# Linear attention of one layer as one program: projections in three fp32r passes, alternating banks for the queries, quotients four units late

**Trace summary.** How to read it: one execution, slowest core, us unless ns; L and a number is a source line. 1 busy time by engine, 2 the same in 40 slices (tenths; PEclk the granted TensorE clock), 3 DMA queues, 4 the chain that set the end, 5 groups by cost and what they waited for, 6 DMA issues and landing times. The chain is left out here.

```text
span 3584.6 us, 32335 instructions
## 1 busy us (share of the span) xinstructions
PE 2857.5 (80%) x12086; PEld 2117.3 (59%) x12086; DVE 1539.8 (43%) x2325; ACT 809.5 (23%) x1117; POOL 259.9 (7%) x251
## 2 busy tenths in 40 slices
PE   4998687989449956999899769995972976928884
PEld 2564355578449934966587535553972536727773
DVE  2214886332425434123227068883126533215554
ACT  1000012020125502211222234442102111014451
POOL 0000000000110020000000033330002200020002
PEclk9999898999569957988799989996985986969996
DMA  4400002120078631100113121103211001066664
GB/s 158 166 14 14 3 17 81 68 96 1 17 255 285 224 96 67 32 18 12 61 62 122 65 85 61 61 30 106 67 54 48 0 1 53 1 182 223 234 214 152
DMA packets 110467, 314.12 MB, mean 88 GB/s; under 512 B 40860, under 2 KB 50741, under 8 KB 101156
## 3 DMA queue, kind: packets, MB, share of 16 engines
q1 hardware_dynamic: 70572, 224.26, 18.1%
q10 hardware_dynamic: 21856, 57.43, 4.3%
q0 software_dynamic: 17920, 30.81, 3.2%
HBM read 215.33 MB, written 97.05 MB: 87 GB/s over the span
## 5 line engine op out<-in xcount | busy, mean ns | idle before, releaser
L2021 PE MATMUL ps<-g_p,g_h 125*128 125x418 f32 x960 | 341.8, 516 | 50.3 <-DMA g_h<-h_projected 50.3
L2021 PEld LDWEIGHTS ps<-g_p,g_h 125*128 125x128 f32 x960 | 182.8, 191 | 207.1 <-issue 156.3
L1043 PE MATMUL ps<-e_wh,e_xh 128*128 128x384 f32 (+1 forms) x600 | 221.0, 368 | 0.5 <-DVE e_wl L1262 0.5
L1043 PE MATMUL ps<-e_wh,e_xl 128*128 128x384 f32 (+1 forms) x600 | 214.7, 358 | 0.0
L1043 PE MATMUL ps<-e_wl,e_xh 128*128 128x384 f32 (+1 forms) x600 | 214.3, 357 | 0.0
L215 PE MATMUL ps<-la_w,normed 128*125 128x384 f32 x480 | 156.6, 490 | 6.7 <-DMA la_w<-in_L_kv 6.7
L1272 DVE TENSOR_TENSOR e_xl<-ps,e_xh 128x768 fp32r<-128x768 f32 x68 | 65.1, 958 | 214.6 <-ACT e_xh L1213 214.6
L1140 PE MATMUL ps<-ident,e_x 128*128 128x128 f32 x408 | 59.1, 284 | 114.1 <-DMA e_x<-expert_rows 114.1
L1043 PE MATMUL ps<-w_hi,h_hi 128*125 128x384 f32 x320 | 114.0, 356 | 42.1 <-DVE w_lo L2609 42.0
L2297 PE MATMUL ps<-g_p,normed 125*128 125x418 f32 x360 | 130.1, 523 | 19.5 <-DVE g_p L2476 19.5
L2112 DVE SCALAR_TENSOR_TENSOR ps<-g_rows,g_logits,normed 125x418 f32<-125x418 f32 x120 | 127.1, 1068 | 33.0 <-DMA g_bias<-in_L_b 15.6
(11 more groups left out here) (413 smaller groups left out, 5825.1 us busy)
## 6 DMA issues: line engine op xcount, KB each, us to landing
e_w<-in_L_experts SPq DMA_DIRECT2D x32, 1152.0 KB, 6.2
e_w<-in_L_experts SPq DMA_DIRECT2D x18, 1536.0 KB, 7.1
e_x<-expert_rows SPq DMA_DIRECT2D x68, 384.0 KB, 5.2
expert_rows<-e_y ACTq DMA_DIRECT2D x68, 384.0 KB, 3.7
expert_rows<-attT ACTq DMA_DIRECT2D x13, 1536.0 KB, 6.6
e_w<-in_L_experts SPq DMA_DIRECT2D x18, 768.0 KB, 5.2
h<-normed SPq DMA_DIRECT2D x48, 209.0 KB, 1.9
h_projected<-gp_h ACTq DMA_DIRECT2D x40, 250.0 KB
```

What stands on the lines that cost most here:

```text
L1043: mm = nc.tensor.matmul(out, lhs[a], rhs[b], start=(start and m == 0), stop=(stop and m == 2))
L2021: mm = nc.tensor.matmul(ps[:, f, 0:CW], h_sb[:, i % 2, t, P * f:P * f + P], pr[:, n % 2, t, :], start=(t == 0), stop=(t == TILES - 1))
```

**Old kernel.**

- median of three runs: 3583.74 us (3577.38 to 3588.89)
- profiled execution: 3586.41 us
- its span: 3584.6 us
- mean granted clock: 0.877
- TensorE busy: 2857.5 us (80%)
- VectorE, ACT, POOL busy: 1539.8, 809.5, 259.9 us

**Computes.**

```python
q, k, v = split(x @ w_qkv)                       # 1250 x 768 each
q = elu(q) + 1;  k = elu(k) + 1
attn = einsum('bhnd,bhmd->bhnm', q, k)
attn = attn / sum(attn, axis=-1, keepdims=True)
out = einsum('bhnm,bhmd->bhnd', attn, v)         # then w_proj
```

**Change tried.** The three blocks become one. All projections use `three_passes`; the nodes are split into `hi` (new tile) and `lo` (`k.lo`), the weights into halves as they come. A single raw buffer holds the weights of one group; its halves lie in two sets of buffers, which borrow space from `att_lo`, and for the queries from the halves of a key group. The cleared rows come from a tile of their own of 768 columns, read four times over. The key sums are products with two columns of ones; VectorE copies one column of them, and multiplies the mask by it (`denb`). Queries use banks 0 to 2 and 3 to 5 in turn, and numerator and denominator of a column group (a unit, 18 in all) banks 6 and 7. Unit v's products stand behind the projection of unit v + 4.

The diff, cut to its core:

```diff
-                for j in range(4):
-                    if j >= 2:
-                        sp.wait_ge(kv_done, TILES * (j - 1))
-                    sp.dma_start(wk[:, j % 2, :, :], w_kv[j]).then_inc(wl[j % 2], 16)
+                for i in range(KV + FC):
+                    if i >= 1:
+                        sp.wait_ge(s["w_split"], i)
+                    src = w_kv[i] if i < KV else w_q[i - KV]
+                    sp.dma_start(weight(i)[0].rearrange("p (f n) -> p f n", f=FC), src).then_inc(s["w_in"], 16)
...
             @block.tensor
+                for j in range(KV):
+                    pe.wait_ge(s["w_split"], j + 1)
+                    for t in range(TILES):
+                        n = j * TILES + t
+                        if n >= 8:
+                            pe.wait_ge(s["kv_out"], n - 7)
+                        for f in range(FC):
+                            if n == 0:
+                                pe.wait_ge(s["split"], f + 1)
+                            mm = three_passes(nc, ps[0:NT, n % 8, 0:HALF], (hi[:, f, tile_cols(t)], lo[:, f, tile_cols(t)]),
+                                              (wh[:, f, :], wr[:, f, :]), f == 0, f == FC - 1)
+                        mm.then_inc(s["kv_done"], 1)
+                for p in range(FC):
+                    pe.wait_ge(s["kv_out"], NKV - 7 + p if p < 3 else NKV)
...
-                        mm = nc.tensor.matmul(ps[:, p, P:2 * P], kv[:, t, P * p:P * p + P], k.ones[0:NT, :],
+                        mm = nc.tensor.matmul(ps[:, p, P:P + 2], kv[0:NT, t, P * p:P * p + P], k.ones[0:NT, 0:2],
...
+                def numden(v):
+                    pe.wait_ge(s["q_out"], v // CH + 1)
+                    if v >= 1:
+                        pe.wait_ge(s["nd_out"], v)
+                    p, c = v // CH, v % CH
+                    nc.tensor.matmul(ps[:, 6, 0:CW], kvb[:, p, :], q[:, p % 2, cols(c)], start=True, stop=True)
+                    nc.tensor.matmul(ps[:, 7, 0:CW], denb[:, p, :], q[:, p % 2, cols(c)], start=True, stop=True)\
+                        .then_inc(s["nd_done"], 1)
+                for u in range(UNITS):
+                    p, c = u // CH, u % CH
...
+                    if c == 0:
+                        pe.wait_ge(s["w_split"], KV + p + 1)
+                    if p < 2:
+                        pe.wait_ge(s["masked"], 2 * (u + 1))
+                    elif c == 0:
+                        pe.wait_ge(s["q_out"], p - 1)
+                    for f in range(FC):
+                        mm = three_passes(nc, ps[:, 3 * (p % 2) + c, 0:CW], (wh[:, f, :], wr[:, f, :]),
+                                          (hi[:, f, cols(c)], lo[:, f, cols(c)]), f == 0, f == FC - 1)
+                    if c == CH - 1:
+                        mm.then_inc(s["q_done"], 1)
+                    if u >= LAG:
+                        numden(u - LAG)
+                for v in range(UNITS - LAG, UNITS):
+                    numden(v)
...
             @block.scalar
+                for f in range(FC):
+                    nc.scalar.activation(hi[:, f, :], k.nT[:, f, :], ACT.Copy).then_inc(s["high"], 1)
+                    if f == 1:
+                        weights_high(0)
+                for n in range(2 * TILES):
+                    if n in (1, TILES + 1):
+                        weights_high(n // TILES + 1)
+...
             @block.vector
+                for f in range(FC):
+                    dve.wait_ge(s["high"], f + 1)
+                    nc.vector.tensor_tensor(lo[:, f, :], k.nT[:, f, :], hi[:, f, :].bitcast(F32), ALU.subtract)
+                    if f == 1:
+                        weights_low(0)
+                for n in range(NKV):
+                    if t == 2 and j + 1 < KV:
+                        weights_low(j + 1)
...
+                for p in range(FC):
+                    nc.vector.tensor_scalar(three(qlow), banks, 0.0, None, ALU.min).then_inc(s["q_low"], 1)
+                    if p >= 1:
+                        numden(CH * p - 2)
+                    dve.wait_ge(s["q_exp"], p + 1)
+                    nc.vector.scalar_tensor_tensor(out=three(q[:, p % 2, :]), in0=banks, scalar=0.0, in1=three(qlow),
+                                                   op0=ALU.max, op1=ALU.add).then_inc(s["q_out"], 1)
+                    if p + 2 < FC:
+                        weights_low(KV + p + 2)
+                    if p >= 1:
+                        numden(CH * p - 1)
+                    numden(CH * p)
```

More of the change, by code:

```diff
@@ L186, in linear_attention_stage @@
     nc, ps = k.nc, k.ps
-    wl = [k.sem(f"la_weights{h}") for h in range(2)]
+    KV = 4
+    NKV = KV * TILES
+    UNITS = FC * CH
+    LAG = 4
+    s = {n: k.sem("la_" + n) for n in (
+        "high", "split", "w_in", "w_high", "w_split", "kv_done", "kv_low", "kv_exp", "kv_out", "state", "sums", "masked",
+        "q_done", "q_low", "q_exp", "q_out", "nd_done", "inverted", "nd_out")}
     cleared, zeroed = k.sem("rows_cleared"), k.sem("la_zeroed")
     blocks = rows_dram.rearrange("(b p) n -> p b n", p=P)
-    kv_done, kv_low, kv_exp, kv_out = k.sem("la_kv_done"), k.sem("la_kv_low"), k.sem("la_kv_exp"), k.sem("la_kv_out")
@@ new lines, in linear_attention_stage @@
+        extra = k.sb("la_w_parts", [P, FC * HALF], F32R, ctx=ctx)
+        with ExitStack() as held:
+            low = k.sb("la_low", [P, 2, HALF], ctx=held)[0:NT]
+        low_parts = k.sb("la_low_parts", [P, D], F32R, ctx=ctx)
+        zeros = k.sb("la_zeros", [P, D], ctx=ctx)
+        ks = k.sb("la_key_sums", [P, FC], ctx=ctx)
+        att = k.att_lo.rearrange("p f n -> p (f n)")
+        W = FC * HALF
+        kv_high = [att[:, 0:W], att[:, W:2 * W]]
+        kv_rest = [att[:, 2 * W:3 * W], extra[:]]
@@ new lines, in _ @@
+                        mm.then_inc(s["kv_done"], 1)
+                for p in range(FC):
+                    pe.wait_ge(s["kv_out"], NKV - 7 + p if p < 3 else NKV)
+                    for t in range(TILES):
+                        nc.tensor.matmul(ps[:, p, 0:P], kv[0:NT, t, P * p:P * p + P], kv[0:NT, t, D + P * p:D + P * p + P],
+                                         start=(t == 0), stop=(t == TILES - 1))
+                    for t in range(TILES):
+                        mm = nc.tensor.matmul(ps[:, p, P:P + 2], kv[0:NT, t, P * p:P * p + P], k.ones[0:NT, 0:2],
+                                              start=(t == 0), stop=(t == TILES - 1))
+                    mm.then_inc(s["state"], 1)
@@ L231, in _ @@
[L231 to L245, removed]
@@ L270, in linear_attention_stage @@
[L270 to L321, removed]
-                            nc.vector.scalar_tensor_tensor(out=q[:, p % 2, :].rearrange("p (c n) -> p c n", c=CH),
-                                                           in0=ps[:, 0:CH, 0:CW], scalar=0.0,
-                                                           in1=qlow[:].rearrange("p (c n) -> p c n", c=CH),
-                                                           op0=ALU.max, op1=ALU.add).then_inc(q_out, 1)
[L326 to L331, removed]
-                                nc.vector.reciprocal(rec[:, n % 2, :], ps[:, 5 + n % 2, 0:CW]).then_inc(inverted, 1)
-                                dve.wait_ge(inverted, n + 1)
-                                nc.vector.tensor_tensor(k.attT[:, p - 1, cols(c)], ps[:, 3 + n % 2, 0:CW], rec[:, n % 2, :],
-                                                        ALU.mult).then_inc(nd_out, 1)
-                @block.scalar
-                def _(act):
-                    for p in range(FC):
-                        act.wait_ge(q_low, p + 1)
-                        nc.scalar.activation(qlow[:], qlow[:], ACT.Exp).then_inc(q_exp, 1)
@@ new lines, in _ @@
+                for n in range(NKV):
+                    j, t = n // TILES, n % TILES
+                    if t == 2 and j + 1 < KV:
+                        weights_low(j + 1)
+                    out, bank = kv[0:NT, t, HALF * j:HALF * j + HALF], ps[0:NT, n % 8, 0:HALF]
+                    dve.wait_ge(s["kv_done"], n + 1)
+                    if j >= 2:
+                        nc.vector.tensor_copy(out, bank).then_inc(s["kv_out"], 1)
+                        continue
+                    if n >= 2:
+                        dve.wait_ge(s["kv_out"], n - 1)
+                    nc.vector.tensor_scalar(low[:, n % 2, :], bank, 0.0, None, ALU.min).then_inc(s["kv_low"], 1)
+                    dve.wait_ge(s["kv_exp"], n + 1)
+                    nc.vector.scalar_tensor_tensor(out=out, in0=bank, scalar=0.0, in1=low[:, n % 2, :],
+                                                   op0=ALU.max, op1=ALU.add).then_inc(s["kv_out"], 1)
@@ L344, in counts_stage @@
+                for v in range(UNITS - 2, UNITS):
+                    numden(v)
 def counts_stage(k, src_dram, dst_dram, dst_groups_dram):
```

108 lines of the change are left out of this document (72 added, 36 removed).

**Effect.** Faster: a run takes 1.5% less time than it did.

The changed kernel took 3526.88 us (median of four, 3522.21 to 3534.65) against 3582.34 for the kernel before in the same rounds: ratio 0.9851, 95% interval 0.983 to 0.9871. It is faster by about 55 us. The forecast was 3517, so 10 us of the 66.6 did not come. The profiled execution took 3522.21 us, its span 3520.4.

The account below looks back on a forecast made before the run. TensorE bound keys, values and state; in the queries nothing was full, chain after chain. Products minus 20.6, seam minus 4.4 and queries minus 41.6 made minus 66.6 us, so 3517 us, range 3503 to 3544.

Parts of the forecast that it names:

- the likeliest case: Whole kernel: the stage ends 66.6 us earlier, at 338.9 us, giving 3517 us; chance 0.85.
- signs of being wrong: TensorE waiting for a weight load, clock under 1.00 between 80 and 310 us, or stage end outside 327 to 366.
- Opening: Start of the stage: TensorE waits longer for split operands, starts at 66.9 us, first tile done at about 73.7.
- The 1.5 us for the clock: Opening: added for three more microseconds at clock 0.50 once the tiles run steadily (0 to 3).
- Keys and values: 39 more tiles of 18 passes, 3.16 us each, 123.3 us, ending at 198.5 us: minus 20.6 us.
- Loads and fills: Weight loads and cleared rows: fills back up until about 125 us, cost taken as 0, other end plus 5.
- State: Between values and queries: 240 half-products in 27.1 us, narrow ones gain nothing; seam minus 4.4 us, queries start at 225.6.
- the fall to 1.2 GHz: Rival in the state: two-column products cost the clock, 23.5 us plus some 3 in the queries, 3544 us; chance 0.07.
- Query loop: Query projections with lagged quotients: 15.9 us per chunk, 86.6 us to the 14th numerator, including 5.0 of waits.
- the second rival: Query part: short waits of 0.2 to 1.0 us cost the clock, plus 68 us, 3585 us; chance 0.05.
- Tail: Last four units with nothing beside them: 20.2 us, last quotient 3.6, plus 2.8 for two of four at 1.2 GHz.
- The slower rival: Keys and values: the three passes run at 1.2 GHz, plus 107 us, 3624 us; chance 0.03.

**Why the prediction was right, and where it was off.**

The time lies in the range, the sign and the kind of gain were right, and the likeliest case was 10 us too good. The state did not take 27 us at clock 1.00, and so one of its own signs of being wrong came: the clock was under 1.00 between 80 and 310 us (0.96 over the whole, all of it lost in the state and the first query passes).

- *Opening*: first product forecast for 66.9 us, measured 67.03, though the stage began 0.67 us earlier. The 1.5 us for the clock were not needed: it was at 2.4 GHz before the first tile was done (0.98 from 73 to 76 us).
- *Keys and values*: 3.16 us a tile, as forecast; end at 196.6, forecast 198.5.
- *Loads and fills*: as forecast. The fills backed up (15.4 us to landing in the median, before 6.6) and weight loads took up to 10.4 us. Behind the first load ACT waited once, 4.0 us for query weights, and TensorE never.
- *State*: this is the step that failed. I priced it at 27.1 us and gave the fall to 1.2 GHz a chance of 0.07. It came, in part: 32.9 us in one profile, 38.1 in another. My case against it was the stretch from 44 to 47 us, which kept 1.00 with sparse transposes. That clock had been full since the start of the program, and the stretch was the wrong relative; the right one was the router's, products of 8 columns, without a pause, at 0.50 to the end. The forecast of nothing gained by the narrow products themselves was right: 2.16 us from group to group for 20 at 2.4 GHz (198.83 to 200.99), 0.108 each. For this the Trainium skill's section LDWEIGHTS (TensorE: Matmul & The Clock Gate) gave the right figure: columns / 1.2, which is 107 ns for 128. The 25 ns of its section Back-to-back issue gap did not apply: they are for a product by itself, and that section says that they leave the weight load out.
- *Query loop*: 68.8 us from the first numerator of the loop to the 14th (248.59 to 317.40), forecast 85.3 - 17.2 = 68.1. Chunk period 16.0, forecast 15.9. That this fits so well is luck, for two terms were off and cancel: the waits came to 0.67 us per chunk where 1.4 were put (0, 0.19 and 0.48, not 0.2, 0.2 and 1.0), and a unit with its numerator and denominator took (16.00 - 0.67) / 3 = 5.11 us, not 4.84. The first five units cost 1.8 us more, at 1.2 GHz left over from the state (clock 0.64 from 230 to 235 us). The short waits did not cost the clock: 1.00 throughout, so the second rival did not come. The rule of the Trainium skill's section on psum-queue depth-cycling (TensorE: Matmul & The Clock Gate), by which the loop would have oscillated, did not hold here. One argument against the second rival was a misreading, though: the gaps of the old query part were not all of 4 to 5 us, and this row of the timeline before has one under 1:

```profile
392.31 5.26 PE L306 MATMUL ps<-la_q,la_kvb 128*128 128x418 f32 x8 [0.78 <-DVE attT L334]
```

- *Tail*: mis-sized by 3.8 us. From the 14th numerator to the end it took 31.9, forecast 28.0: all four pairs ran at 1.2 GHz, not two, which is 2.8 us, and each took 329.33 - 322.62 - 3.58 = 3.13 us there, not twice 1.40. The wait for the quotient, 3.58, was as put (3.66).
- The slower rival did not come: the clock was 1.00 from 76 us to the end of the values.

Sum of the differences: minus 1.9, plus 5.8, plus 1.8, plus 0.7, plus 3.8 is 10.2 of the 10.4 between 338.9 and 349.3.

**What to carry to other kernels.**

A matrix product is not made cheaper by giving it fewer columns once the load of its weights sets its pace (0.108 us with two columns here, 0.112 with 128), and it can cost the clock of what stands around it; replacing narrow products by wide ones made this stage 8 us shorter (13 against the second profile of the changed kernel). When a chain through another engine hides behind matrix work, count how many of its links stand alone at the end: a lag of four units shortened the query part by 61 us and left four units exposed, and a second pair of banks, free by then, took 12 of the tail's 32 us off. Put the work that needs no load before the work that waits for one.

**What the runs showed of the hardware.**

TensorE's clock fell while the engine issued without a pause. In the kernel with the narrow products last, 120 of 128 columns took 13.56 us at clock 1.00. The 120 of two columns right behind them took 20.76 us: the clock was 1.00 up to 215 us, 0.57 from 215 to 220 and 0.50 from there to 235, with TensorE busy all the time. The Trainium skill (TensorE: Matmul & The Clock Gate, The HAM clock gate) says that the ratio follows how busy the engine has been. The busy time in the rows does not tell it here, 5.00 of 5 us at either clock; what changed before the fall was the kind of product. When the clock falls is not fixed against the code: the changed kernel had a state part of 32.9 and of 38.1 us in two profiles, with a clock of 1.00 and of 0.75 from 200 to 205 us.
